# Four transfers of x, and a first chunk of wv that GpSimd splits, at the start of an adaLN block

**Profile.** One profiled execution on the slowest core, in us unless ns is written; L12 is line 12 of the kernel. 1 busy time (PEld: TensorE's weight loads), 2 busy tenths in 40 slices (PEclk: granted clock), 3 DMA queues, 4 the chain that ended last, 5 costly groups with the idle time before them and its releaser, 6 DMA issues.

```text
span 182.0 us, 2699 instructions; the slowest of 8 cores (180.6 to 182.0 us)
## 1 busy us (share of the span) xinstructions
PE 173.2 (95%) x872; PEld 136.3 (75%) x872; DVE 121.9 (67%) x306; ACT 116.6 (64%) x239; POOL 98.9 (54%) x60
## 2 busy tenths in 40 slices
PE   6997999999979999999999999999999999899993
PEld 2466877675665888898888889778788888787672
DVE  1282642569755889688679867989787965688113
ACT  2329653556998785967676696829966788634410
POOL 1003522582977988695597759747998092500000
PEclk9999999999999999999999999999999999999999
DMA  4999997119999930995499189999187260000001
GB/s 78 251 208 337 371 290 230 52 38 175 304 313 315 355 122 13 293 256 192 126 263 296 71 250 251 296 329 361 39 212 226 58 215 21 0 4 2 0 0 58
DMA packets 8948, 33.08 MB, mean 182 GB/s; under 512 B 995, under 2 KB 1251, under 8 KB 8038
## 3 DMA queue, kind: packets, MB, share of 16 engines
q1 hardware_dynamic: 8934, 32.91, 60.1%
HBM read 32.65 MB, written 0.26 MB: 181 GB/s over the span
## 4 chain that ended last, share of the span: by engine, by line
PE 75%; DVE 9%; DMA 6%; ACT 4%; issue 3%; SPq 1%; ACTq 0%; DVEq 0%
PE kv_bank L380 10%; PE out_bank L481 8%; PE s_bank L440 7%; DMA wv_raw<-wv_dram 6%; PE o_bank L467 6%; PE q_bank L413 6%; PE kv_bank L394 5%; PE t_bank L453 4%; PE s_bank L363 3%; PE s_bank L629 3%; PE q_bank L349 2%; PE q_bank L409 2%; PE q_bank L421 2%; PE kv_bank L340 2%; PE o_bank L394 2%
## 5 line engine op out<-in xcount | busy, mean ns | idle before, releaser
L1185 POOL TENSOR_TENSOR wo_lo<-wo_raw,wo_hi 128x1024 fp32r<-128x1024 f32 x15 | 35.9, 2400 | 15.9 <-ACT wo_hi L963 15.8
L1005 ACT ACTIVATE probs<-probs,neg_max 128x512 f32<-128x512 f32 (+3 forms) x32 | 17.7, 553 | 11.6 <-DVE neg_max L753 11.5
L1191 POOL TENSOR_TENSOR wq_lo<-wq_raw,wq_hi 128x1024 fp32r<-128x1024 f32 x10 | 23.8, 2404 | 0.2 <-ACT wq_hi L963 0.2
L1161 POOL TENSOR_TENSOR wv_lo<-wv_raw,wv_hi 128x512 fp32r<-128x512 f32 x8 | 10.5, 1317 | 22.4 <-ACT wv_hi L963 22.4
L656 DVE TENSOR_TENSOR pT_lo<-t_bank,pT_hi 128x512 fp32r<-128x512 f32 (+3 forms) x32 | 15.4, 484 | 4.4 <-ACT pT_hi L963 4.4
L1026 ACT ACTIVATE probs<-probs,row_inv 128x512 f32<-128x512 f32 (+3 forms) x32 | 17.2, 558 | 0.6 <-DVE row_inv L761 0.5
L963 ACT ACTIVATE wo_hi<-wo_raw 128x1024 fp32r<-128x1024 f32 x16 | 16.9, 1058 | 0.8 <-PE out_bank L481 0.8
L1161 POOL TENSOR_TENSOR wk_lo<-wk_raw,wk_hi 128x512 fp32r<-128x512 f32 x8 | 10.3, 1289 | 9.7 <-ACT wk_hi L963 9.7
L963 ACT ACTIVATE pT_hi<-t_bank 128x512 fp32r<-128x512 f32 (+3 forms) x32 | 13.9, 437 | 1.8 <-PE t_bank L453 1.8
L1176 POOL TENSOR_TENSOR kT_lo<-k_cos,kT_hi 128x512 fp32r<-128x512 f32 x8 | 10.3, 1289 | 8.5 <-ACT kT_hi L963 8.4
L453 PE MATMUL t_bank<-ident_sb,probs 128*128 128x128 f32 x80 | 14.0, 276 | 0.3 <-ACT probs L1026 0.3
(11 more groups left out here) (252 smaller groups left out, 488.1 us busy)
## 6 DMA issues: line engine op xcount, KB each, us to landing
wq_raw<-wq_dram SPq DMA_DIRECT2D x16, 512.0 KB, 11.8
wo_raw<-wo_dram SPq DMA_DIRECT2D x16, 512.0 KB, 8.8
wmod_sb<-wmod_late_dram SPq DMA_DIRECT2D x4, 1024.0 KB, 6.6
wmod_sc_sb<-wmod_sc_dram SPq DMA_DIRECT2D x4, 512.0 KB, 13.4
wv_raw<-wv_dram SPq DMA_DIRECT2D x4, 512.0 KB, 9.2
wk_raw<-wk_dram SPq DMA_DIRECT2D x8, 256.0 KB, 10.3
w_first<-w_dram SPq DMA_DIRECT2D x1, 1024.0 KB, 16.1
wv_raw<-w_dram SPq DMA_DIRECT2D x1, 1024.0 KB, 10.4
```

Source lines behind the costliest of these rows:

```text
L1005: nc.scalar.activation(probs[t][:, :], probs[t][:, :], ACT.Exp, bias=neg_max[:, t:t + 1], scale=-1.0, accum_out=row_sum[:, t:t + 1]).then_ ...
L1161: nc.gpsimd.tensor_tensor(parts[1][at], parts[RAW][at], as_f32(parts[0][at]), ALU.subtract).then_inc(done, 1)
L1185: nc.gpsimd.tensor_tensor(wo_s[1][:, w % WO_RING, :, :], wo_raw[:, w % WO_RING, :, :], as_f32(wo_s[0][:, w % 2, :, :]), ALU.subtract).then ...
L1191: nc.gpsimd.tensor_tensor(wq_s[1][:, w % WQ_RING, :, :], wq_raw[:, w % WQ_RING, :, :], as_f32(wq_s[0][:, w % 2, :, :]), ALU.subtract).then ...
```

**Old kernel.**

- time, median of 3 (lowest to highest): 184.01 us (183.93 to 184.1)
- time of the profiled execution: 184.12 us
- its span, slowest core (all cores): 182.0 us (180.6 to 182.0)
- granted TensorE clock, all cores: 1.0
- TensorE busy (matmul): 173.2 us, 95%
- VectorE busy: 121.9 us, 67%
- ScalarE busy: 116.6 us, 64%
- GpSimd busy: 98.9 us, 54%
- chain that ended last, share of the span: TensorE 75%, VectorE 9%, transfers 6%, ScalarE 4%

**Computes.**

```python
mod = (silu(c) @ wmod).reshape(2, 6, 1, 512)          # sa, ca, ga, sb, cb, gb
h = layernorm(x) * (1 + ca) + sa                      # x: (2, 512, 512) f32
q, k, v = h @ wq, h @ wk, h @ wv                      # 32 heads of 128; 8 key/value heads
q, k = rope(q), rope(k)
att = softmax(causal(q @ k.T / sqrt(128)))
x = x + ga * ((att @ v) @ wo)
h = layernorm(x) * (1 + cb) + sb
x = x + gb * ((silu(h @ w1.T + b1) * (h @ w2.T + b2)) @ w3.T + b3)
```

**Change tried.** x comes in four transfers, one for each tile, each with a semaphore of its own, instead of two. wv's first half comes as chunk 0 alone, and chunk 1 after the first keys' weights. GpSimd makes the high and the low part of wv's chunk 0, so ScalarE does not. VectorE normalises the later 384 columns of all four tiles, and reads the first scale and shift after the first of them; ScalarE normalises only chunk 0 of its two tiles and then modulates chunk 0. The dummies ahead of the first `scale_shift` are seven of 512 columns and four of 128, where there were eight of 512.

```diff
@@ -121,7 +121,7 @@
         gate_bank, value_banks = s_banks[0], [s_banks[1], kv_bank]
 
 
-        x_in = [sem(f"x_in{n}") for n in range(2)]
+        x_in, wv_first_in, wv_first_hi = [sem(f"x_in{i}") for i in range(NT)], sem("wv_first_in"), sem("wv_first_hi")
         sc_in, wv_in = [sem(f"sc_in{n}") for n in range(KC)], [sem(f"wv_in{n}") for n in range(2)]
         wk_in = [sem(f"wk_in{n}") for n in range(2)]
         wq_in, wo_in = [sem(f"wq_in{n}") for n in range(WQ_RING)], [sem(f"wo_in{n}") for n in range(WO_RING)]
@@ -210,9 +210,8 @@
             def load_sc(n):
                 sp.dma_start(wmod_sc_sb[:, n, :, :, :], wmod_sc[n]).then_inc(sc_in[n], 16)
 
-            def load_wv(n):
-                chunks = slice(2 * n, 2 * n + 2)
-                sp.dma_start(wv_s[RAW][:, chunks, :], wv[0, :, chunks, :]).then_inc(wv_in[n], 16)
+            def load_wv(chunks, landed):
+                sp.dma_start(wv_s[RAW][:, chunks, :], wv[0, :, chunks, :]).then_inc(landed, 16)
 
             def load_wv_again(n):
 
@@ -232,19 +231,20 @@
                     sp.wait_ge(mod_summed, n)
                 sp.dma_start(wmod_sb[:, :, :], wmod_late[n]).then_inc(wmod_in, 16)
 
-            def load_x(n):
-                width = X_HALF if n == 0 else X_HALF - KC
-                sp.dma_start(x_sb[:, n, 0:width], x[:, n, 0:width]).then_inc(x_in[n], 16)
-
-            load_x(0)
-            load_x(1)
+            def load_x(i):
+                cols = slice(i % 2 * HID, X_HALF if i == 1 else (i % 2 + 1) * HID)
+                sp.dma_start(x_sb[:, i // 2, cols], x[:, i // 2, cols]).then_inc(x_in[i], 16)
+
+            for i in range(NT):
+                load_x(i)
             load_sc(0)
-            load_wv(0)
+            load_wv(slice(0, 1), wv_first_in)
             load_sc(1)
             load_wk(0)
+            load_wv(slice(1, 2), wv_in[0])
             load_wq(0)
             load_sc(2)
-            load_wv(1)
+            load_wv(slice(2, KC), wv_in[1])
             load_wq(1)
             load_sc(3)
             sp.dma_start(tables_sb[:, :], tables).then_inc(tables_in, 16)
@@ -323,9 +323,10 @@
 
             def turn_x(k):
 
-                for done in (x_normed, x_normed_act):
-                    pe.wait_ge(done, NT // 2 if k == 0 else NT)
-                if k > 0:
+                pe.wait_ge(x_normed, NT // 2 if k == 0 else NT // 2 + NT)
+                if k == 0:
+                    pe.wait_ge(x_normed_act, NT // 2)
+                else:
                     pe.wait_ge(h_raw, k)
                     pe.wait_ge(h_own_made, k)
                 for i in range(NT):
@@ -353,6 +354,8 @@
             def first_v(k, tiles, parts=(0, 1)):
 
                 pe.wait_ge(h_hi, k + 1)
+                if k == 0:
+                    pe.wait_ge(wv_first_hi, 1)
                 for a in parts:
                     for i in tiles:
                         for b in range(2 - a):
@@ -510,10 +513,12 @@
 
             pe.wait_ge(ones_made, 1)
             warm(5, k_cos[:, :], kv_bank)
-            pe.wait_ge(x_in[0], 16)
-            warm(2, k_cos[:, :], kv_bank)
             pe.wait_ge(x_in[1], 16)
             warm(1, k_cos[:, :], kv_bank)
+            pe.wait_ge(x_in[2], 16)
+            warm(1, k_cos[:, :], kv_bank)
+            pe.wait_ge(x_in[3], 16)
+            warm(4, ones_f[:, :], kv_bank)
             pe.wait_ge(c_ready, 1)
             scale_shift(0)
             pe.wait_ge(norm_ready, 1)
@@ -675,6 +680,10 @@
                 link(nc.vector.scalar_tensor_tensor(out=t, in0=y, scalar=v, in1=y, op0=ALU.mult, op1=ALU.mult))
                 link(nc.vector.scalar_tensor_tensor(out=y, in0=t, scalar=-3.0, in1=y, op0=ALU.add, op1=ALU.mult))
 
+            def normalise(i, cols):
+                nc.vector.tensor_scalar(x_tile(i, cols), x_tile(i, cols), moments[:, i, 0:1], rstd[:, i, :],
+                                        ALU.subtract, ALU.mult).then_inc(x_normed, 1)
+
             def read_scale_shift(n):
                 dve.wait_ge(sc_made, n + 1)
                 nc.vector.tensor_copy(mod[:, 0, 0, n:n + 1], t_banks[1][:, 0:1])
@@ -816,7 +825,7 @@
             nc.vector.memset(k_cos[:, :], 1.0).then_inc(ones_made, 1)
             nc.vector.memset(eps_sb[:, :], EPS).then_inc(eps_made, 1)
             for i in range(NT):
-                dve.wait_ge(x_in[i // 2], 16)
+                dve.wait_ge(x_in[i], 16)
                 last = nc.vector.bn_stats(stats[:, i, :], x_tile(i, slice(0, HID)))
 
                 if i == 1:
@@ -833,12 +842,15 @@
             rsqrt()
             nc.vector.scalar_tensor_tensor(out=shift[:, :, :], in0=moments[:, :, 0:1], scalar=-1.0, in1=rstd[:, :, :],
                                            op0=ALU.mult, op1=ALU.mult).then_inc(norm_ready, 1)
-            for cols in FIRST_COLS:
-                for i in range(NT // 2):
-                    nc.vector.tensor_scalar(x_tile(i, cols), x_tile(i, cols), moments[:, i, 0:1], rstd[:, i, :],
-                                            ALU.subtract, ALU.mult).then_inc(x_normed, 1)
+            for i in range(NT // 2):
+                normalise(i, FIRST_COLS[0])
+            normalise(0, FIRST_COLS[1])
+            read_scale_shift(0)
+            for i in range(1, NT):
+                normalise(i, FIRST_COLS[1])
             for k in range(KC):
-                read_scale_shift(k)
+                if k > 0:
+                    read_scale_shift(k)
                 if 1 <= k < KC - 1:
                     sum_scale_shift(k + 1)
                 h_low(k)
@@ -1037,19 +1049,16 @@
                 high(wq_s[0][:, w % 2, :, :], wq_raw[:, w % WQ_RING, :, :], wq_hi)
 
 
-            act.wait_ge(x_in[0], 16)
+            act.wait_ge(x_in[1], 16)
             nc.scalar.activation(c_tanh[:, :], cT, ACT.Tanh, scale=0.5).then_inc(c_tanh_made, 1)
             act.wait_ge(eps_made, 1)
             nc.scalar.activation(table[:, :], eps_sb[:, :], ACT.Sqrt)
             act.wait_ge(moments_made, 1)
             nc.scalar.activation(rstd[:, :, :], moments[:, :, 1:2], ACT.Sqrt, bias=eps_sb[:, :]).then_inc(root_made, 1)
             act.wait_ge(norm_ready, 1)
-            for n, cols in enumerate(FIRST_COLS):
-                if n == 1:
-                    wv_high(0, 0)
-                for i in range(NT // 2, NT):
-                    nc.scalar.activation(x_tile(i, cols), x_tile(i, cols), ACT.Identity, bias=shift[:, i, :],
-                                         scale=rstd[:, i, :]).then_inc(x_normed_act, 1)
+            for i in range(NT // 2, NT):
+                nc.scalar.activation(x_tile(i, FIRST_COLS[0]), x_tile(i, FIRST_COLS[0]), ACT.Identity, bias=shift[:, i, :],
+                                     scale=rstd[:, i, :]).then_inc(x_normed_act, 1)
             modulate(0)
             wk_high(0)
             wv_high(1, 0)
@@ -1162,7 +1171,7 @@
 
             def wv_low(k):
 
-                low(wv_s, np.s_[:, k % KC, :], wv_hi, k + 1, wv_lo)
+                low(wv_s, np.s_[:, k % KC, :], wv_hi, k, wv_lo)
 
             def wk_low(g):
                 low(wk_s, np.s_[:, g % 2, :, :], wk_hi, g + 1, wk_lo)
@@ -1202,7 +1211,10 @@
             pool.wait_ge(ones_made, 1)
             nc.gpsimd.affine_select(ident, ones_f[:, :], [[1, P]], ALU.is_equal, 0.0, base=0,
                                     channel_multiplier=-1).then_inc(ident_made, 1)
-            wv_low(0)
+            pool.wait_ge(wv_first_in, 16)
+            nc.gpsimd.tensor_copy(wv_s[0][:, 0, :], wv_s[RAW][:, 0, :]).then_inc(wv_first_hi, 1)
+            pool.wait_ge(wv_first_hi, 1)
+            nc.gpsimd.tensor_tensor(wv_s[1][:, 0, :], wv_s[RAW][:, 0, :], as_f32(wv_s[0][:, 0, :]), ALU.subtract).then_inc(wv_lo, 1)
             wk_low(0)
             for k in range(1, KC):
                 wv_low(k)
```

**Outcome.** New time over old: 1.0136, so slower.

The changed kernel took 186.4 us (median of 4, 185.9 to 187.25) against 183.97 us (median of 4, 183.41 to 184.1): the ratio is 1.0136, with a 95% interval of 1.0094 to 1.0177. I had forecast 182.9 us. The profiled execution took 185.9 us.

The account below looks back on a forecast made before the run. TensorE sets the end, its start held by wv's first transfer; first four value matmuls done at about 16.6 instead of 17.7 us, a gain of about 1.1 us carried to the end, giving 182.9 us (range 182.3 to 183.8).

Parts of the forecast that it names:

- wv's first chunk is half the bytes, it lands at 12.9 to 13.4 us: At the start: wv's chunk 0, half the bytes of the transfer before, lands at 12.9 to 13.4 us instead of 13.91 us.
- From there to 40 us the chain is TensorE's own work: After the first four value matmuls, to 40 us: only TensorE's work bounds, so the 1.1 us gain carries to the end.
- pushed-back transfers: Rival: four x transfers delay later ones, GpSimd's copy is slow, low part after 17 us; 184.6 us; chance of slower 0.07.
- GpSimd copies, then subtracts: After wv's chunk 0 lands: high part at 14.2 to 14.7 us, low part at 15.4 to 15.9 us; subtraction 1.26 us.
- The gain is about 1.1 us: At the value projection: the first four matmuls are done at about 16.6 us instead of 17.7 us.
- VectorE's four normalisations end before the second turn wants them: At the start: four 384-column normalisations instead of two, 0.47 us each, end near 14.8 us, before the second turn.

**Why the prediction was wrong.**

The main cause of the slowdown is the changed transfers (x and wv's first half cut into transfers with rows of half the length, wv's second chunk moved behind the keys' weights), not the moved work. The kernel before with only the new transfers took 186.37 us (ratio 1.011, 1.0023 to 1.0196); the change with the old transfers and all of its new work took 183.63 us against 183.87 us (ratio 0.9982, 0.995 to 1.0014). The whole change took 186.4 us. They made later transfers late; the one that cost most was the third chunk of scale and shift weights, which landed at 22.7 us instead of 18.8 us in the median core.

- **"wv's first chunk is half the bytes, it lands at 12.9 to 13.4 us": failed.** It landed at 14.96 us in the slowest core and at 14.3 us in the median one, where both chunks together had landed at 13.91 and 13.1 us. I had counted bytes. But the transfers ahead of it had become late: the last of x came at 10.0 instead of 8.6 us and the first chunk of scale and shift weights at 11.9 instead of 10.2 us (medians). With the same x and wv cut in partition halves with 4 KB rows, the chunk of scale and shift weights came at 11.5 us, and the kernel took 185.15 us against 184.19 us (ratio 1.0055, 1.0023 to 1.0086): three more transfers have a price even with long rows. The Trainium skill, page "DMA: Bandwidth & Descriptors", section "Rules for kernel authors", says that two transfers to disjoint partition halves should be one, as both use the same engines; this measurement agrees.
- **"From there to 40 us the chain is TensorE's own work": failed, and this cost the time.** It was true of the trace before, but only because every later transfer came in time. VectorE sums the third chunk of scale and shift weights ahead of h's low part for chunk 1, and after the change TensorE waited for that part in six of the eight cores, by 0.60 to 1.75 us. In the slowest core 2.60 us passed from the landing (23.46 us) to the key product that needs that part (26.06 us). By this figure, an estimate, the chunk could have landed 0.4 to 3.7 us later in the cores before without holding TensorE; it landed 3.9 us later in the median core. The first key product of chunk 0 was 0.39 us later than in the slowest core before, and from the last key product of chunk 0 to the first of chunk 1 went 3.62 us instead of 1.54 us: 2.08 of the 2.47 us were lost at this wait (the profile shows 1.52 us of it as idle, because it counts TensorE as busy until the modelled end of the query product before). Those six had spans of 183.3 to 184.2 us; the two in which it landed by 18.1 us had 181.5 and 181.1 us. With only that chunk issued later in the kernel before (it changed places with the fourth), so that it landed at 23.07 us in one core, TensorE waited 1.95 us there and that core's span was 183.8 us, instead of 181.1 us in the earlier trace of the kernel before; over all executions the cores at a granted clock of 0.997 or more had a median span of 183.1 us against 181.2 us measured beside them. With the chunk issued earlier in the changed kernel, the time stayed at 186.2 us (median of nine executions), as the fourth chunk, late too, held TensorE for 1.06 us in the slowest core. I had named pushed-back transfers, but expected them to hurt through wv's low part (after 17 us, 184.6 us), not through a transfer five places behind, whose slack I had not read. The low part did come after 17 us, at 17.05 us, but TensorE waited only 0.37 us for it.
- **"GpSimd copies, then subtracts": the mechanism was right, the start was wrong.** The copy took 0.68 us, the subtraction 1.27 us; starting at 15.01 us, they gave the low part at 17.05 us, not at 15.4 to 15.9 us.
- **"The gain is about 1.1 us": too large even without the cuts.** With the old transfers the value projection started at 14.75 us instead of 15.68 us (medians of the cores), but wv's low part held it again in two cores, by 0.46 and 0.76 us, and the first key product of chunk 0 started at 20.28 us instead of 20.78 us: half a microsecond. I had taken the sum from one of the two cores in which wv landed last (13.91 and 13.96 us); in another it landed as early as 10.65 us and did not bound the start.
- **"VectorE's four normalisations end before the second turn wants them": held.** They ended at 15.9 us in the slowest core instead of 14.8 us, as x had come later, but TensorE's turn of chunk 1 still followed its scale-and-shift matmuls, near 19.7 us, without a wait for them.

Putting back either cut takes away most of the loss. With x alone put back to two transfers the kernel took 184.68 us (1.0042, 1.0 to 1.0084), with wv alone put back 184.36 us (1.0027, 0.9991 to 1.0063); whether the two prices simply add up, these intervals do not tell. Twice as many, half as long rows in the two x transfers, their number kept, changed nothing (ratio 1.0, 0.9974 to 1.0027); three more transfers with long rows, in the kernel before, did not make the third chunk late (18.6 us in the median core). So neither short rows of x nor the number of transfers alone explains a queue that is 4 us late; short rows of wv alone were not tried. What the combination does inside the transfer engines stays open. Two things go with it in the traces. First, a few of the 16 engines fall behind: in the slowest core after, the 16 parts of that third chunk landed from 16.2 to 23.5 us with a median of 18.0 us; in core 6 before, from 17.1 to 19.7 us with a median of 18.6 us. In this core the median part is even earlier than before, and only the last ones are late. The Trainium skill, page "DMA: Bandwidth & Descriptors", section "Why a DMA increments its semaphore by 16 and not by 1", says that a transfer runs on up to 16 engines that finish independently, and only the full count means that all has landed; the spread of 7.3 us here agrees. Over the cores, the last part came 0.5 to 2.4 us behind the median one before, and 2.4 to 5.9 us behind it in the six cores with the late chunk after. Second, SyncE's issue was held up. Its rows in the timeline after, slowest core:

```profile
2.66 0.43 SPq L211 DMA_DIRECT2D wmod_sc_sb<-wmod_sc_dram  x1
...
3.75 2.35 SPq L211 DMA_DIRECT2D wmod_sc_sb<-wmod_sc_dram  x1
...
7.56 1.72 SPq L197 DMA_DIRECT2D wq_raw<-wq_dram  x1
9.32 1.33 SPq L211 DMA_DIRECT2D wmod_sc_sb<-wmod_sc_dram  x1
```

and before, slowest core:

```profile
2.65 0.49 SPq L211 DMA_DIRECT2D wmod_sc_sb<-wmod_sc_dram  x1
...
4.57 0.76 SPq L211 DMA_DIRECT2D wmod_sc_sb<-wmod_sc_dram  x1
```

The third chunk's issue ended at 10.7 us instead of 5.3 us. In the executions before and after, with the work alone, the transfers alone, and each cut put back, it ended after 9.4 us in nine cores, and in those the chunk had landed at 22.1 us or later; in all the others it had landed by 20.9 us. From issue to landing the chunk took no longer than before (14.1 us in the slowest core after, 14.4 us in both slowest cores before). Whether the held issue makes the engines uneven, or uneven engines hold the issue, was not shown.

**What to carry to other kernels.**

A transfer queue that is full to its end is one schedule: before a load at its head is cut or moved, read the slack of every load behind it, not only of the one that is on the chain. Read landings on all cores, by the last of their parts. Measure a change of transfers and a change of work each by itself; here the first alone lost 1.1% and the second, with three engines rearranged, gave nothing that could be measured.

**What the runs showed that I had not expected.**

A slow row takes as long whether it has 2 or 4 KB. Means of the rows in core 6, in two stretches of 2 us from 8 to 12 us: a 4 KB row took 316 and 358 ns before the change; after it a 4 KB row took 200 and 206 ns, and a 2 KB row 258 and 318 ns. From 14 to 16 us it was 202 ns before, and 186 ns (4 KB) and 97 ns (2 KB) after. These means hide two kinds of rows. The median is 159 or 160 ns for 4 KB and 84 or 85 ns for 2 KB in each of these stretches, so most short rows do take half the time. The rest is slow: in all eight cores from 8 to 12 us, 21% of the 4 KB rows before took more than 300 ns, 603 ns on average; after the change 28% of the 2 KB rows did, 645 ns on average. What makes a row slow was not shown. It is not its length alone: from 3 to 8 us 15% of the 4 KB rows before were slow (646 ns on average), and with short rows in the two x transfers only, 10% of the 2 KB rows (638 ns).

With a longer wait TensorE's clock fell as well. With the third chunk issued late, two cores waited 1.88 and 1.95 us at the first key product of chunk 1 and kept the full clock; the other six waited 2.05 to 3.72 us, and in each the granted clock fell. The stretches of 24 to 30 and 30 to 40 us (us, then busy time of each engine, granted clock, share of the transfer engines, GB/s), core 0, which waited 1.95 us:

```profile
24.00:30.00 6.00, 4.33 (x23) 3.73 (x24) 4.08 (x10) 2.31 (x4) 0.00 (x1) 1.00 0.64 206
30.00:40.00 10.00, 10.00 (x45) 7.46 (x44) 4.50 (x11) 4.02 (x8) 5.14 (x5) 1.00 0.16 52
```

and core 1, which waited 3.72 us:

```profile
24.00:30.00 6.00, 2.28 (x5) 1.18 (x5) 2.41 (x5) 0.59 (x2) 0.42 (x1) 0.81 0.90 292
30.00:40.00 10.00, 10.00 (x42) 8.23 (x41) 2.85 (x9) 3.84 (x7) 1.29 (x1) 0.77 0.20 67
```

A mean of 0.77 is a time at 2.4 GHz and a time at 1.2 GHz: in stretches of 2 us core 1 was granted 0.50 from 28 to 34 us and 1.00 again from 36 us. At 0.50 its matmuls of 512 columns followed each other every 0.43 us, in core 0 every 0.23 us. From the first key product of chunk 1 to that of chunk 2 core 0 took 4.90 us (25.67 to 30.57) and core 1 7.67 us (28.57 to 36.24); their spans were 183.8 and 189.7 us.
